# A decoder layer on one core: negated scores with a minimum, one alternated row of exponentials, and the probability column fetched by its own transfer

**Trace summary.** How to read it: one execution, slowest core, us unless ns; L and a number is a source line. 1 busy time by engine, 2 the same in 40 slices (tenths; PEclk the granted TensorE clock), 3 DMA queues, 4 the chain that set the end, 5 groups by cost and what they waited for, 6 DMA issues and landing times. The chain is left out here.

```text
span 4191.0 us, 89377 instructions
## 1 busy us (share of the span) xinstructions
PE 3820.1 (91%) x24432; PEld 2875.0 (69%) x24432; DVE 3298.0 (79%) x4298; ACT 3114.5 (74%) x5465; POOL 2877.5 (69%) x2357
## 2 busy tenths in 40 slices
PE   6888899989999899998999989998999989999875
PEld 4665677766777667776677666776677766777642
DVE  6996589974999659995799758997599975999522
ACT  6995489944999359983699647995599945999311
POOL 4996189952999339992599717996289943999201
PEclk9999899999999899999999999999899999999888
DMA  4112034430444214442244413444144421444145
GB/s 140 54 53 66 15 130 151 153 115 34 143 150 155 79 56 151 150 138 67 88 152 151 135 47 111 152 150 126 40 130 151 153 97 53 149 150 138 61 172 180
DMA packets 181985, 480.57 MB, mean 115 GB/s; under 512 B 23056, under 2 KB 25872, under 8 KB 165264
## 3 DMA queue, kind: packets, MB, share of 16 engines
q1 hardware_dynamic: 169360, 435.86, 31.8%
q0 software_dynamic: 12416, 42.21, 3.0%
HBM read 407.67 MB, written 61.93 MB: 112 GB/s over the span
## 5 line engine op out<-in xcount | busy, mean ns | idle before, releaser
L1427 POOL TENSOR_TENSOR hC<-hs,c_bc 128x512 f32<-128x512 f32 x2048 | 2548.0, 1312 | 172.7 <-DVE hs L1221 163.6
L1221 DVE TENSOR_TENSOR_SCAN hs<-dA,ps 128x512 f32<-128x512 f32 x2048 | 2356.2, 1202 | 81.0 <-PE ps L581 66.6
L866 ACT ACTIVATE dA<-dtT,a_neg 128x508 f32<-128x508 f32 x2048 | 1419.1, 710 | 29.2 <-issue 15.2
L906 ACT ACTIVATE v_tok<-x1T,b_tok 128x512 f32<-128x512 f32 x2048 | 1406.3, 712 | 38.5 <-PE ps L581 37.2
L581 PE MATMUL ps<-ident,v_tok 128*128 128x128 f32 x8192 | 1246.7, 275 | 83.9 <-DVE hs L1221 66.0
L581 PEld LDWEIGHTS ps<-ident,v_tok 128*128 128x128 f32 x8192 | 969.3, 141 | 499.7 <-issue 264.4
L570 PE MATMUL ps<-ident,hC 128*128 128x128 f32 x8192 | 1246.9, 275 | 46.8 <-POOL hC L1427 13.3
L570 PEld LDWEIGHTS ps<-ident,hC 128*128 128x128 f32 x8192 | 945.6, 140 | 118.0 <-POOL hC L1427 112.7
L490 PE MATMUL ps<-w_gu,x2T 128*128 128x512 f32 x1216 | 618.8, 608 | 0.8 <-DVE acc L1113 0.8
L1443 POOL TENSOR_TENSOR v_tok<-alibi,negm 128x2048 f32<-128x2048 f32 x32 | 144.5, 4514 | 397.8 <-DVE hs L1274 330.8
L507 PE MATMUL ps<-w_down,hT 128*128 128x512 f32 x548 | 279.9, 600 | 8.0 <-ACT hT L840 8.0
(11 more groups left out here) (167 smaller groups left out, 3122.6 us busy)
## 6 DMA issues: line engine op xcount, KB each, us to landing
c_bc<-c_dram SPq DMA_DIRECT2D x512, 256.0 KB, 3.4
w_gu<-in_gu SPq DMA_DIRECT2D x128, 1024.0 KB, 7.0
w_down<-in_down SPq DMA_DIRECT2D x118, 512.0 KB, 3.9
xg<-xs_dram SPq DMA_DIRECT2D x120, 260.0 KB, 3.7
ys_dram<-pbc SPq DMA_DIRECT2D x110, 256.0 KB, 3.4
x_raw<-in_x SPq DMA_DIRECT2D x8, 1024.0 KB, 6.1
dA<-in_ctx SPq DMA_DIRECT2D x8, 1024.0 KB, 5.3
uT<-k_one SPq DMA_DIRECT2D x128, 64.0 KB, 2.0
```

Of the source, the lines that this page charges most:

```text
L866: act_fn(dA[:, c, :, 1:P], dtT[:, c, :].rearrange("p (b t) -> p b t", b=GB)[:, :, 1:P], ACT.Exp, scale=a_neg[:, c, bass.ds(n, 1)]).then_in ...
L906: act_fn(v_tok[:, slot, b, :], u_tok[:, b, :], ACT.Copy, scale=b_tok[:, b, bass.ds(n, 1)]).then_inc(v_act, 1)
L1221: v.tensor_tensor_scan(hs[:, c, :], dA[:, c, :, :].rearrange("p b t -> p (b t)"), bank(4 + (DC * j + c) % 3), 0.0, ALU.mult, ALU.add).then ...
L1427: g_.tensor_tensor(hC[:, c, :], hs[:, c, :], c_bc[:, j % AHEAD, :], ALU.mult).then_inc(hc_done, 1)
```

**Old kernel.**

| | us or share |
|---|---|
| median of 3 runs | 4204.9 (4197.53 to 4205.03) |
| profiled execution, its own time | 4192.68 |
| its span | 4191.0 |
| TensorE busy | 3820.1 (91%) |
| VectorE busy | 3298.0 (79%) |
| ScalarE busy | 3114.5 (74%) |
| GpSimd busy | 2877.5 (69%) |
| mean granted TensorE clock | 0.962 of full speed |

**Computes.**

```python
def step(h, inp):
    dt, b, xt, c = inp
    dA = jnp.exp(dt[:, :, None] * A)
    h = dA * h + dt[:, :, None] * b[:, None, :] * xt[:, :, None]
    y = jnp.einsum('bdn,bn->bd', h, c)
    return (h, y)
...
scores = jnp.einsum('bqghd,bkgd->bghqk', Q, K)
scores = scores + m * rel[None, None, None]
scores = jnp.where(mask[:, None, None, None, :], scores, neg)
w = jax.nn.softmax(scores, axis=-1)
out = jnp.einsum('bghqk,bkgd->bqghd', w, V)
...
top_val, top_idx = jax.lax.top_k(logits, K)
probs = jnp.zeros_like(logits).at[jnp.arange(T)[:, None], top_idx].set(jax.nn.sigmoid(top_val))
xin = probs.T[:, :, None] * x[None]
gu = jnp.einsum('etd,edf->etf', xin, gate_up_w)
gate, up = jnp.split(gu, 2, axis=-1)
h = jax.nn.silu(gate) * up
expert_out = jnp.einsum('eti,eid->etd', h, down_w)
```

**Patch.** Scores are stored negated (score times -1 minus bias), a minimum gives the softmax shift without a further negation, and the exponential has scale -1. In the first row of a group the exponentials of heads 2 and 3 alternate with the copies of the turned probabilities. Two of the four copies of the next group's turned input move behind the last attention output's copy. The tile's probability column is brought by one transfer of 128 single elements from `xs_dram` into one of three buffers; the picking on GpSimd, the sum on VectorE and the ownership table go. ScalarE's tanh moves from slot 11 to slot 10 of a tile.

```diff
-        p_own = sb("p_own", [P, E])
-        p_half = sb("p_half", [P, 1])
+        p_half = sb("p_half", [P, TPR])
...
+            def load_p(tile, q, e):
+
+                rows = xs_dram.rearrange("(t p) d -> t p d", p=P)[tile]
+                sp.dma_start(p_half[:, q:q + 1], rows[:, bass.ds(e + (D - 1), 1)],
+                             allow_slow_non_contiguous=True).then_inc(p_in[q], 16)
...
                         load_gu((q + 1) % TPR, e)
+                        load_p(tile + 1, (q + 1) % TPR, e)
...
                     last_down(q, e)
                     load_rows(tile + TPR, q)
+                    load_p(tile + TPR, q, e)
...
-                if s == 11:
-                    act.wait_ge(ph_done, t + 1)
-                    tanh(u, 7, p_half[:, 0:1])
+                if s == 10:
+                    act.wait_ge(p_in[q], 16 * (g * ROUNDS + r + 1))
+                    tanh(u, 7, p_half[:, q:q + 1])
...
-                               bias=mx[:, b % 2, r:r + 1]).then_inc(s_exp, 1)
+                            act_fn(probs[b % 2][:, j, c, :], probs[b % 2][:, j, c, :], ACT.Exp, scale=-1.0,
+                                   bias=mx[:, b % 2, r:r + 1]).then_inc(s_exp, 1)
...
-                softmax_exp(0)
-                turned_probs(0)
+                softmax_exp(0, (0, 1))
+                for c in range(2, KV):
+                    turned_probs(0, (c - 2,))
+                    softmax_exp(0, (c,))
+                turned_probs(0, (2, 3))
...
-                    turned_xhat(i + 1)
+                    turned_xhat(i + 1, (0, 1))
                 turned_ao(GB - 1)
+                if more:
+                    turned_xhat(i + 1, (2, 3))
...
-                if s == 5:
-                    dve.wait_ge(p_picked, t + 1)
-                    v.tensor_reduce(p_half[:, :], p_own[:, :], AX.X, ALU.add).then_inc(ph_done, 1)
                 if s == 9:
-                    dve.wait_ge(ph_done, t + 1)
-                    glu(u, 7, p_half[:, 0:1])
+                    dve.wait_ge(p_in[q], 16 * (g * ROUNDS + r + 1))
+                    glu(u, 7, p_half[:, q:q + 1])
...
-                v.tensor_tensor(owner[:, :, :], tiles, first_tile[:, :].unsqueeze(1).to_broadcast([P, TILES + 1, E]), ALU.is_ge)
...
-                        v.tensor_tensor(p4[:, j, :, :], bank(j).rearrange("p (c k) -> p c k", c=KV),
-                                        bias[:, j, :, :], ALU.add).then_inc(s_added, 1)
+                        v.scalar_tensor_tensor(p4[:, j, :, :], bank(j).rearrange("p (c k) -> p c k", c=KV), -1.0,
+                                               bias[:, j, :, :], ALU.mult, ALU.subtract).then_inc(s_added, 1)
                     dve.wait_ge(s_added, HPG * (bb + 1))
-                    link(v.tensor_reduce(rs[:, :], p4.rearrange("p j c k -> p (j c) k"), AX.X, ALU.max))
-                    v.tensor_scalar(mx[:, b % 2, :], rs[:, :], -1.0, None, ALU.mult).then_inc(s_max, 1)
+                    v.tensor_reduce(mx[:, b % 2, :], p4.rearrange("p j c k -> p (j c) k"), AX.X, ALU.min).then_inc(s_max, 1)
...
-            def pick_p(g, r, q):
-
-                pool.wait_ge(xg_in[q], 16 * (g * ROUNDS + r + 1))
-                pool.wait_ge(h_done, g * UNITS + GB + r * TPR + q)
-                pool.wait_ge(owner_done, g + 1)
-                g_.tensor_tensor(p_own[:, :], xg[:, q, D:],
-                                 owner[:, bass.ds(r * TPR + q, 1), :].rearrange("p a e -> p (a e)"),
-                                 ALU.mult).then_inc(p_picked, 1)
```

More of the change, by code:

```diff
@@ L106, in decoder_layer_kernel @@
         slot = sb("slot", [P, 2 * GB], I32)
-        owner = sb("owner", [P, TILES + 1, E])
+        turn_on = sb("turn_on", [P, 1])
         owner_f = sb("owner_f", [P, TILES + 1])
@@ L121, in decoder_layer_kernel @@
         mx = sb("mx", [P, 2, HEADS])
-        rs = sb("rs", [P, HEADS])
         sums = sb("sums", [P, HEADS])
@@ L229, in decoder_layer_kernel @@
         xT_done = sem("xT_done")
-        p_picked = sem("p_picked")
-        owner_done = sem("owner_done")
-        ph_done = sem("ph_done")
+        p_in = [sem(f"p_in{q}") for q in range(TPR)]
         m_done = sem("m_done")
@@ L345, in head @@
                         load_gu(0, e)
+                        load_p(0, 0, e)
             def round_(i, r, ffn, last):
@@ L435, in _ @@
             last_down(1, e)
+            load_p(1, 1, e)
             sp.wait_ge(gu_ready, u0)
@@ L439, in _ @@
             load_gu(2, e)
+            load_p(2, 2, e)
             sp.wait_ge(d_ready, u0 + 1)
@@ L875, in context, with turned_xhat @@
                 act_fn(k_one[:, :], bank(0), ACT.Copy).then_inc(k_done, 1)
-            def turned_xhat(g):
-                for c in range(DC):
+            def turned_xhat(g, chunks=range(DC)):
+                for c in chunks:
                     act.wait_ge(xhT_ready, DC * g + c + 1)
@@ L963, in group, with softmax_exp, turned_probs @@
                     act_fn(qT[:, c, :], bank(c), ACT.Copy, scale=float(1.0 / np.sqrt(DH))).then_inc(q_done, 1)
-                def softmax_exp(b):
+                def softmax_exp(b, heads=range(KV)):
                     act.wait_ge(s_max, i * GB + b + 1)
-                    for c in range(KV):
+                    for c in heads:
                         for j in range(HPG):
                             r = j * KV + c
-                            act_fn(probs[b % 2][:, j, c, :], probs[b % 2][:, j, c, :], ACT.Exp,
+                            act_fn(probs[b % 2][:, j, c, :], probs[b % 2][:, j, c, :], ACT.Exp, scale=-1.0,
                                    bias=mx[:, b % 2, r:r + 1]).then_inc(s_exp, 1)
-                def turned_probs(b):
+                def turned_probs(b, heads=range(KV)):
                     bb = i * GB + b
-                    for c in range(KV):
+                    for c in heads:
                         act.wait_ge(pt_ready, KV * bb + c + 1)
@@ L1036, in last_step @@
                 u = G * UNITS + GB + r * TPR + q
-                act.wait_ge(ph_done, t + 1)
-                tanh(u, 1 + q, p_half[:, 0:1])
+                act.wait_ge(p_in[q], 16 * (G * ROUNDS + r + 1))
+                tanh(u, 1 + q, p_half[:, q:q + 1])
                 copy_h(u, 4)
@@ L1071, in end @@
                     assert self.n == self.per, self.n
-            link = Link(dve_link, 23)
+            link = Link(dve_link, 19)
             u_order = Link(u_link, 4)
@@ L1368, in last_step @@
                 u = G * UNITS + GB + r * TPR + q
[L1369 to L1372, removed]
+                dve.wait_ge(p_in[q], 16 * (G * ROUNDS + r + 1))
+                glu(u, 1 + q, p_half[:, q:q + 1])
                 dve.wait_ge(last_ys_out[q], 16 * (r + 1))
@@ L1405, in scatter_rows @@
                 pool.wait_ge(sort_done, g + 1)
-                g_.tensor_tensor(owner[:, :, :], owner[:, :, :], past, ALU.subtract).then_inc(owner_done, 1)
+                g_.tensor_tensor(turn_on[:, :], ones[:, 0:1], ones[:, 0:1], ALU.mult)
                 for m in range(2 * GB):
@@ L1437, in group @@
                         for c in range(DC):
-                            if ffn and j % 4 == 1 and c == 0:
-                                pick_p(i - 1, r, j // 4)
                             times_c(i, HN + r * RN + j, j, c, 1 + r * TPR + j // 4)
@@ L1472, in _ @@
             group(GROUPS - 1, True, more=False)
-            with pool.Fori(0, ROUNDS) as r:
-                for q in range(TPR):
-                    pick_p(GROUPS - 1, r, q)
             for q in range(TPR):
```

**Outcome.** Run time went down by 1.3%.

The changed kernel takes 4145.9 us (median of 4 runs, 4142.5 to 4150.5), the kernel before 4201.2 us in the same comparison (4186.7 to 4205.0). The ratio is 0.987, with a 95% interval of 0.9854 to 0.9886: 55 us, or 1.3%, faster. The forecast was 4177 us with a range of 4152 to 4202 us.

A forecast was written before the change was run, and what follows sets the result against it. It took first-row exponentials to be held by the negated maximum, and the scan by engines 96 to 98.4% busy, ScalarE fullest. Gains of 22 + 5 + 1 = 28 us led from 4205 to 4177 us, range 4152 to 4202 us.

The forecast's parts named there:

- The negation ends with GpSimd's bias addition, and the first row pays for it: Attention, first row of a group: negating 16 maxima takes 2.26 us beside GpSimd's bias addition; without it exponentials start 2.3 us earlier.
- That attention gives 22 us: Attention: 2.3 us from the earlier exponentials and 0.4 us from alternating with copies, 2.7 us a group, 8 groups, 22 us.
- Later rows hide the same stall: Attention, later rows: the wait is hidden, as exponentials end at 1458.4 and busy TensorE turns them only at 1460.8.
- That the scans give 5 us: Scan, 105 tiles: each loses 0.208 us of GpSimd, not the fullest engine; about a quarter of 22 us counts, 5 us.
- That the end gives 1 us: Expert tiles alone at the end: ScalarE's 29.6 us wait for the probability is slack behind TensorE and row loads; 1 us.
- The strongest way to the other side: Probability transfers on a shared queue: 120 holding their tiles 0.3 us each cost 36 us, ending about 4213 us; slower 0.08.

**Why the prediction was right on the side and half the size.**

The kernel became 55 us faster (4201.2 to 4145.9 us), where 28 us were forecast: 22 us for attention, 5 us for the scans, 1 us for the end. The main cause of the measured gain is the removal of one small operation: VectorE's negation of 16 maxima. Put back alone (as a product with 1.0 behind the minimum) it made the changed kernel 34 us slower, 4179.7 us; against the changed kernel with one spare reduction a tile on VectorE, which has the same scans and was timed beside it (4151.9 us), it is 28 us. The second cause is ScalarE's tanh one slot earlier in each expert tile of 16 slots: put back alone it made the scans 10 us longer. The attention part of the change alone gave 31 us (4166.8 against 4197.5 us; 26 to 40 us by the interval of the ratio), the transfer and the earlier tanh alone 20 us (4177.1 us). Two steps of the forecast failed by about 9 us each: attention was sized at 22 us and gave 31, and the scans were sized at 5 us, without a term for the tanh, and gave 13.

**The negation ends with GpSimd's bias addition, and the first row pays for it: right, in size too.** The forecast said that the exponentials of a group's first row would begin 2.3 us earlier and the row would be 0.4 us shorter. In the traces ScalarE's wait from its last copy of the queries to the first exponential is 8.5 us in all 8 groups with the second operation, and 6.2 us in all 8 without it; the row itself went from 7.9 to 7.6 us. The 16 values take 2.26 to 2.30 us when GpSimd adds a bias beside them and 0.17 us when it does not. The reduction of 2048 values, on the other hand, takes 2.29 us in all four rows. The Trainium skill, "VectorE: DVE Perf Modes", section on the perf-mode tier table, lets a `tensor_scalar` from fp32 SBUF run in a mode that uses two ports and a `tensor_reduce` not; "SBUF — State Buffer", section on the two separate sides, calls the port pair that such a mode of VectorE shares with GpSimd an exclusive lock, held for the whole instruction. The trace agrees with what the two give together: 2.27 against 0.17 us for the one, the same 2.29 us beside GpSimd and without it for the other.

**That attention gives 22 us: the mis-sized term, it gave 31.** The forecast multiplied one row's gain by the groups and took TensorE's clock as it was. The first rows did come out 2.6 us shorter, 21 us in 8 groups, but neither the whole of that reaches the stage nor is it all that the stage gains, since the stages between the scans do not all run at one clock. These windows (us; busy PE, PEld, DVE, ACT, POOL; then the granted clock) are the fourth, sixth and seventh such stage of the changed kernel with the second operation put back, and the same three of the changed kernel:

```profile
1865.00:2031.00 166.00, 145.72 (x735) 95.22 (x736) 88.51 (x203) 64.30 (x144) 40.52 (x25) 0.91 0.22 70
...
2861.00:3031.00 170.00, 149.88 (x738) 99.06 (x736) 88.90 (x203) 64.51 (x144) 40.89 (x25) 0.88 0.21 69
3363.00:3532.00 169.00, 150.43 (x738) 99.32 (x737) 89.35 (x204) 66.88 (x148) 40.86 (x25) 0.88 0.21 69
```

```profile
1857.00:2021.00 164.00, 143.28 (x736) 92.57 (x737) 81.87 (x200) 65.30 (x146) 40.70 (x25) 0.93 0.22 71
...
2849.00:3013.00 164.00, 145.39 (x741) 93.43 (x740) 82.40 (x200) 64.33 (x144) 41.35 (x25) 0.92 0.22 71
3345.00:3507.00 162.00, 144.54 (x735) 94.42 (x736) 81.72 (x199) 66.13 (x147) 40.72 (x25) 0.92 0.22 72
```

With the second operation back, the two stages whose granted clock averages 0.88 take 170.5 and 168.6 us by the scan instructions, the one at 0.91 takes 166.7 us. The clock has two levels here, full (2.4 GHz) and half (1.2 GHz). Over 40 such stages (the second to the sixth in eight traces) the length is fitted by 154.8 us, plus 0.35 us for each us at half clock, plus 1.6 us if the second operation is there, with a residual of 0.4 us (root mean square) and of 1.2 us at most. With the second operation put back a stage has 33.6 us at half clock, in the changed kernel 27.2 us: 6.4 times 0.35 is 2.2 us a stage, and 1.6 and 2.2 together are about the 3.7 us by which the seven stages differ (1172.9 against 1147.3 us). The Trainium skill, "TensorE: Matmul & The Clock Gate", section on terms, sets the penalty at half of the time at half clock; that would be 3.2 us a stage, an estimate, and the fit here is lower, 0.35.

That the wait itself brings on the lower clock is only argued: TensorE stands idle ahead of turning the first probabilities for 3.73 us with the operation and 1.43 us without it (third group), but no run held the clock fixed. The half clock also varies from launch to launch. The three traces with the operation have 29.3 to 33.6 us a stage (31.0 in the mean), the five without it 27.2 to 28.7 us (28.3); those means differ by 2.7 us, 0.9 us a stage by the fit. With the 1.6 us that makes some 20 us in 8 groups, an estimate from the fit, close to the 22 forecast. How the rest of the 31 us divides between the change and the way a launch falls stays open.

**Later rows hide the same stall: right.** Counted from the last scan of a group, the first exponential comes later with the second operation back than in the changed kernel by 2.3 us in the middle of the eight groups (1.0 to 3.6), and the end of row 3 by 2.0 to 3.6 us in five of them, though the operation stalls three times a group. In the other three, which have more time at half clock, it is 5.0 to 6.4 us.

**That the scans give 5 us: wrong, they gave 13.** The forecast priced GpSimd's product (0.208 us a tile), took a quarter of it, and named VectorE's reduction (0.13 us a tile) without a price. Put back one at a time they moved the scans by 1 and by -0.4 us. What it never priced was ScalarE's tanh, one slot earlier: with the tanh alone in its old slot the scans were 10 us longer and the kernel 4162.3 us, 16 us slower. Some 2 of the 13 us stay with none of the three. VectorE had waited in every tile at its product with the tanh's result, 5.4 us in the third group's 15 tiles, as the tanh ended only just in time. Why such a wait is not made up is argued and not shown: ScalarE, VectorE and TensorE are each over 96% busy and wait for each other in turn. The move stood in the diff, and the wait in the trace; neither was costed. Part of the relief came back as waits for GpSimd (from 0.5 to 3.6 us in the third group), and the tile gained 0.10 us and not the full wait of 0.36 us.

**That the end gives 1 us: about right.** ScalarE's 29.6 us of waiting for the probability were slack. From the end of the last group's sorting to the end of the kernel it was 171.4 us before, 170.7 us with the transfer part of the change alone and 169.2 us in the changed kernel.

**The strongest way to the other side did not come about.** The probability came by 120 transfers of 128 single elements each. They added 17,274 packets and landed after 6.7 us in the median, but they are issued a tile ahead, and in the list of waits of the whole trace no engine waits for one of them. The tanh, which reads what they bring, waited once, 2.8 us, and that was for TensorE.

**What to carry to other kernels.**

Count a tiny operation by what it waits for and not by its size: 16 values cost 2.3 us here, since GpSimd was running beside them, and taking the operation away by folding the sign into its neighbours was worth 28 to 34 us. Where several engines are all about 96% busy or more, removing a short operation from one of them may bring next to nothing (1 us here), while moving one short result that another engine picks up one slot earlier brings more (10 us here); look in the list of waits for short waits that occur once in every turn. Where TensorE runs at two clocks, compare stages at the same share of half clock before a difference is put down to a change.

**What the runs showed of the hardware.**

A `tensor_scalar` on 128x16 fp32 values took 0.17 us by itself and 2.26 to 2.30 us beside a GpSimd addition of 4.5 us, ending with it; a `tensor_reduce` over 128x2048 took 2.29 us in both cases, and GpSimd's addition 4.5 us in all. A transfer of 128 single fp32 elements from HBM took 0.33 us to issue, 144 packets (17,274 more for 120 transfers), and a median of 6.7 us to landing behind others on its queue, without making the scans longer.
